# Cross-attention and feed-forward block: normalised rows transposed in 32x32 blocks on VectorE and moved by SBUF-to-SBUF DMAs

## The chip, the cores and the metric

One core of one Trainium2 chip. The metric is device time in microseconds (us) of one execution, the median of several runs.

## What is computed

The reference, cut to what matters. x is (4, 2048, 512), the context (4, 128, 384), all in float32.

```python
x = x + xattn(layernorm(x), ctx, w_q, b_q, w_k, b_k, w_v, b_v, w_o, b_o)   # 16 heads of 32
n = layernorm(x)
real = n @ cos(theta + theta_noise)        # 512 x 512
imag = n @ sin(phi + phi_noise)
x = x + sqrt(real * real + imag * imag)
```

In xattn the queries are q = n @ w_q + b_q; each head's scores q k' / sqrt(32) go over 128 context rows, through a softmax, times v; the heads side by side are multiplied with w_o, plus b_o.

## The kernel before

**Tiles and steps.** The 8192 rows are cut into NT = 32 tiles of T = 256 rows (two halves of 128, index w). Five tiles are in work at a time. `steps` runs c from -2 to 34, and in step s each engine works on tile `t1` = s+2 (first layer norm and its transposition), `q_tile` = s+1 (queries and row maxima of the scores), s (scores, exponentials, values), `x2_tile` = s-1 (output projection, residual, second layer norm and its transposition), `ffn` = s-2 (feed-forward) and `done` = s-3 (square root, last addition, store). One loop body per engine is written out by hand, and each engine and the DMA queue of SyncE (SP) run their instructions strictly in that order, held back only by semaphores.

**Products.** Weights and activations are each kept as a high part (rounded to float32r) and a rest, and `product3` (L852) adds three matmuls per 128 rows of contraction: high x high, high x rest, rest x high. So each tile needs its normalised rows transposed and split: `xt1` for the queries, `xt2` for the feed-forward.

**The transposition before.** VectorE's `normalise` (L621) writes `xn[:, part]` (part 0 the first layer norm, part 1 the second). TensorE's `transposes` (L945) turns it, 128x128 at a time, against `ident` into PSUM: 8 transposes per tile and part, 2 x 256 rows into two banks. ScalarE's `transposed_hi` (L501) copies each bank into the high part, and VectorE's `transposed_lo` (L664) writes bank minus high part into the rest. The first norm's eight run near the end of a step (`row_transposes`, L957, called at L1064); of the second norm's, `second_transposes(0)` (four, L1038) runs after the queries and `second_transposes(1)` (four, L1048) after the first half of the maxima scores.

**Order of a step on TensorE (from L1009):** `scores(0)` (waits for `negmax_ready`), `output_projection(0)` and `(1)`, `values(0)`, `scores(1)`, `queries(0)` and `(1)` (wait for VectorE's residual, `x2_ready`), `second_transposes(0)`, `values(1)` (waits for `att_done`), `scores_for_max(0)`, `second_transposes(1)`, `feed_forward(ffn, 0)` and `(1)`, `scores_for_max(1)` (waits for VectorE's `maxima(0)`), `feed_forward(ffn, 2)`, `row_transposes`, `maxima_transposes` (waits for VectorE's `maxima(1)`), `feed_forward(ffn, 3)`.

**Order of a step on VectorE (from L810):** `x_stats`, `add_squares(done, 1)`, `normalise` of t1, then `residual_and_first_half` (two residual additions on the output projection's banks with their statistics, `attended_a(0)`, `normalise` of x2_tile, `attended_b(0)`, `attended_c(0)`, `attended_split(0)`), `query_lo(0)` and `(1)`, `transposed_lo` for xt2, `maxima(0)`, the attended chain of half 1, `maxima(1)`, `add_squares(ffn, 0)`, `transposed_lo` for xt1. ScalarE starts a step with a square, four `exps` and the square root of `done` between two table loads. POOL adds the bias row (`add_bias`, L388) after `normalise` of t1, then the final result (L424).

**The DMA queue of SP** stores one tile and loads one per step (L318): the store waits for `result_ready`, the load for the store of the tile that had its buffer.

## Time and profile before

| What | Value |
|---|---|
| median of 3 runs | 1111.39 us (1110.19 to 1111.49) |
| the profiled execution, its own time | 1111.65 us |
| its span in the profile | 1109.9 us |
| TensorE (PE) busy | 1072.0 us, 97% of the span |
| weight loads (PEld) busy | 844.1 us, 76% |
| VectorE (DVE) busy | 759.3 us, 68% |
| ScalarE (ACT) busy | 552.2 us, 50% |
| GpSimd (POOL) busy | 269.6 us, 24% |
| mean granted TensorE clock, share of full | 0.985 |
| DMA | 44.20 MB, mean 40 GB/s |

The span runs from the first to the last instruction of one execution; the 1.75 us between it and that execution's own time lie around it. A busy share is an average over the whole span. Whether an engine sets the time is read from the chain of waits (the work that ended last, followed back from the last instruction) and from the idle time ahead of single instructions, with what ended it.

### The profile page before, as it was taken

The numbers are of one execution on the slowest core, as the hardware profiler recorded it, in microseconds if no ns is written. First come the engines' busy times: TensorE is split into PE (matmuls) and PEld (weight loads), VectorE is DVE, ScalarE is ACT, GpSimd is POOL, SyncE is SP. The second block draws the span as 40 slices with busy tenths as digits, with TensorE's granted clock in tenths as the row PEclk, the third lists the DMA queues.
The fourth block names the chain that finished last, engine by engine and source line by source line (L and its number), as shares of the span: only waits on it lengthen the run. The fifth ranks groups of instructions, "written<-read, shape, count | busy, mean of one in ns | idle before, by whom it ended". The sixth has DMA issues, their size and how long they took to land.

```text
span 1109.9 us, 22888 instructions
## 1 busy us (share of the span) xinstructions
PE 1072.0 (97%) x9596; PEld 844.1 (76%) x9596; DVE 759.3 (68%) x1203; ACT 552.2 (50%) x929; POOL 269.6 (24%) x303
## 2 busy tenths in 40 slices
PE   6977899999999999999999999999999999999997
PEld 3656687878778787877878787787878778787875
DVE  5998766767766676776667677666767766675651
ACT  4644455544455554545555454555545455554432
POOL 5464122221122222112222211222221122221020
PEclk9988999999999999999999999999999999999999
DMA  9100011100111110011111001111100111100000
GB/s 346 50 13 19 20 39 39 39 9 32 39 39 39 39 39 10 30 40 39 40 39 39 11 30 39 39 39 39 36 14 29 39 40 39 39 20 16 6 39 38
DMA packets 15542, 44.20 MB, mean 40 GB/s; under 512 B 2512, under 2 KB 3024, under 8 KB 15440
## 3 DMA queue, kind: packets, MB, share of 16 engines
q1 hardware_dynamic: 15440, 42.74, 10.6%
q8 instruction: 76, 1.25, 0.5%
q14 instruction: 26, 0.21, 0.1%
HBM read 25.96 MB, written 16.78 MB: 39 GB/s over the span
## 4 chain that ended last, share of the span: by engine, by line
PE 93%; DVE 3%; POOL 1%; issue 1%; DMA 1%; ACT 0%; SPq 0%; POOLq 0%
PE bank L856 66%; PE bank L913 11%; PE bank L902 6%; PE bank L949 5%; PE bank L932 3%; DMA xres<-n_L_ffn_theta_noise_dram 1%; PE bank L965 1%; DVE xn L623 1%; PE bank L871 1%; DVE rowmax L650 1%; PE bank L878 0%; POOL sq_real L372 0%; DVE xres L592 0%; DVE xt L667 0%; POOL angle_part L370 0%
## 5 line engine op out<-in xcount | busy, mean ns | idle before, releaser
L856 PE MATMUL bank<-wsin,xt 128*128 128x512 f32 x768 | 194.6, 402 | 0.5 <-DVE xt L667 0.5
L856 PE MATMUL bank<-wo,att_t 128*128 128x512 f32 x768 | 191.2, 404 | 0.7 <-DVE att_t L699 0.7
L856 PE MATMUL bank<-xt,wq 128*128 128x256 f32 x1536 | 189.3, 282 | 0.0
L856 PE MATMUL bank<-wcos,xt 128*128 128x512 f32 x768 | 187.0, 398 | 1.5 <-issue 0.8
L856 PEld LDWEIGHTS bank<-xt,wq 128*128 128x128 f32 x1536 | 182.5, 188 | 4.7 <-issue 0.5
L384 POOL TENSOR_TENSOR vareps<-meanvar,eps 128x2 f32<-128x2 f32 x64 | 20.6, 323 | 678.8 <-DVE meanvar L631 678.8
L856 PEld LDWEIGHTS bank<-wo,att_t 128*128 128x128 f32 x768 | 143.9, 191 | 37.9 <-issue 0.9
L856 PEld LDWEIGHTS bank<-wcos,xt 128*128 128x128 f32 x768 | 141.8, 188 | 34.6 <-issue 1.2
L856 PEld LDWEIGHTS bank<-wsin,xt 128*128 128x128 f32 x768 | 139.6, 188 | 32.2 <-issue 0.7
L650 DVE TENSOR_REDUCE rowmax<-bank 128x16 f32<-128x2048 f32 x64 | 146.1, 2283 | 3.0 <-PE bank L932 3.0
L667 DVE TENSOR_TENSOR xt<-bank,xt 128x512 fp32r<-128x512 f32 x128 | 85.1, 686 | 84.1 <-ACT xt L504 84.1
L477 ACT ACTIVATE probs<-bank 128x512 f32<-128x512 f32 x256 | 131.6, 600 | 22.0 <-PE bank L902 22.0
L504 ACT ACTIVATE xt<-bank 128x512 fp32r<-128x512 f32 x128 | 73.0, 598 | 85.8 <-PE bank L949 85.8
L493 ACT ACTIVATE sq_imag<-bank 128x512 f32<-128x512 f32 x64 | 38.2, 598 | 140.8 <-PE bank L856 138.4
L424 POOL TENSOR_TENSOR xres<-xres,sq_real 128x512 f32<-128x512 f32 x62 | 78.5, 1291 | 88.5 <-ACT sq_real L532 88.5
L511 ACT ACTIVATE qt<-bank,bq_col 128x256 fp32r<-128x256 f32 x128 | 53.7, 471 | 92.2 <-PE bank L856 92.2
L643 DVE TENSOR_TENSOR xres<-bank,xres 128x512 f32<-128x512 f32 x64 | 44.2, 691 | 71.1 <-PE bank L856 71.1
L493 ACT ACTIVATE sq_real<-bank 128x512 f32<-128x512 f32 x64 | 38.3, 598 | 108.6 <-PE bank L856 108.6
L675 DVE SCALAR_TENSOR_TENSOR qt<-bank,bq_col,qt 128x256 fp32r<-128x256 f32 x128 | 55.6, 478 | 49.2 <-ACT qt L511 49.2
L391 POOL TENSOR_TENSOR xres<-xres,bo_row 128x512 f32<-128x512 f32 x64 | 81.7, 1297 | 30.6 <-DVE xn L623 30.6
L623 DVE TENSOR_SCALAR xn<-xres,meanvar,rstd 128x512 f32<-128x512 f32 x128 | 71.2, 578 | 24.3 <-POOL rstd L386 24.3
L913 PE MATMUL bank<-probs,v_sb 128*32 128x256 f32 x1024 | 81.5, 390 | 2.3 <-ACT probs L477 2.3
(118 smaller groups left out, 1312.6 us busy)
## 6 DMA issues: line engine op xcount, KB each, us to landing
xres<-in_x_dram SPq DMA_DIRECT2D x32, 512.0 KB, 3.4
out_dram<-xres SPq DMA_DIRECT2D x31, 512.0 KB, 2.6
probs<-in_L_xattn_w_q_dram SPq DMA_DIRECT2D x1, 1024.0 KB, 8.9
probs<-in_ctx_dram SPq DMA_DIRECT2D x1, 768.0 KB, 4.7
v_sb<-in_L_xattn_w_k_dram SPq DMA_DIRECT2D x1, 768.0 KB, 6.3
xres<-in_L_ffn_theta_dram SPq DMA_DIRECT2D x2, 256.0 KB, 7.6
xres<-n_L_ffn_theta_noise_dram SPq DMA_DIRECT2D x2, 256.0 KB, 7.8
probs<-in_L_ffn_theta_dram SPq DMA_DIRECT2D x2, 256.0 KB, 6.1
```

Of the source, the lines that this page charges most:

```text
L391: last = pool.tensor_tensor(xres[:, tile.slot, w], xres[:, tile.slot, w], bo_row[:], ALU.add)
L424: pool.tensor_tensor(xres[:, done.slot, w], xres[:, done.slot, w], sq_real[:, done.parity, w], ALU.add).then_inc(result_ready, 1)
L477: act.activation(probs[:, h, j].rearrange("p i t -> p (i t)"), bank[:, HEAD_BANK + j], ACT.Exp, scale=SCALE).then_inc(exp_done, 1)
L493: act.activation(sq_real[:, tile.parity, u] if u < SUB else sq_imag[:], bank[:, FFN_BANK[u], :], ACT.Square).then_inc(sq_done, 1)
L504: act.activation(xt[:, 0, 2 * k:2 * k + 2].rearrange("p f t -> p (f t)"), bank[:, banks[k], :], ACT.Copy).then_inc(ready, 1)
L623: last = dve.tensor_scalar(xn[:, part, w], xres[:, tile.slot, w], meanvar[:, r, 0:1], rstd[:, r:r + 1], ALU.subtract, ALU.mult)
L650: dve.tensor_reduce(rowmax[:, w].rearrange("p (j e) -> p j e", j=HG)[:, :, 0:NG], bank[:, HEAD_BANK:HEAD_BANK + HG].rearrange("p j (g k) - ...
L667: dve.tensor_tensor(xt[:, 1, 2 * k:2 * k + 2].rearrange("p f t -> p (f t)"), bank[:, banks[k], :], xt[:, 0, 2 * k:2 * k + 2].rearrange("p ...
L675: last = dve.scalar_tensor_tensor(qt[:, 1, g], bank[:, Q_BANK[k], T * i:T * (i + 1)], bq_col[:, g:g + 1], qt[:, 0, g].bitcast(F32), ALU.ad ...
L856: last = pe.matmul(out_, left(a, f), right(b, f), start=(f == 0 and n == 0), stop=(f == FT - 1 and n == 2))
L902: last = pe.matmul(bank[:, HEAD_BANK + j, T * i:T * (i + 1)], left, right, start=(n == 0), stop=(n == 3), tile_position=(HD * j, 0))
L913: last = pe.matmul(bank[HD * j:HD * (j + 1), VALUES_BANK + i, T * part:T * (part + 1)], ones[:] if part else v_sb[:, s.batch, HD * n:HD * ...
```

## The change

For most tiles TensorE no longer transposes the normalised rows. VectorE's `transpose_blocks` turns every 32x32 block of `xn[:, part]` in place of its own partitions and writes them to a staging tile (`stage`, which is the `angles` tile, free once the weights are made). That takes two instructions per tile and part. SP's `move_blocks` then issues 16 DMAs of 32 partitions x 256 floats (32 KB) each, which bring block row i, block column j from partitions 32i to partitions 32j, back into `xn[:, part]` (`moved`). ScalarE's `moved_hi` copies the 128x1024 floats into the high part with one instruction, and VectorE's `moved_lo` writes the rest with one. The first norm is done so for tiles 5 to 31 (27 tiles, `rows1_moved`), the second for tiles 2 to 30 (29 tiles, `rows2_moved`); the others stay on TensorE.

In a step, `transpose_blocks(0)` follows `normalise` of t1, and the first norm's split stands where it stood, at the end. `transpose_blocks(1)` stands where `transposed_lo` for xt2 stood, and the second norm's split moves to the next step: on ScalarE after the four `exps` at its start, on VectorE ahead of the residual.

```diff
+FIRST_MOVED_1 = 5
+FIRST_MOVED_2 = 2
+BLOCK = 32
+BLOCKS = P // BLOCK
+MOVED = 16 * BLOCKS * BLOCKS
...
+        stage = [angles[:, 2 * part:2 * part + 2].rearrange("p w d -> p (w d)") for part in range(2)]
+        moved = [xn[:, part].rearrange("p w d -> p (w d)") for part in range(2)]
...
+                def move_blocks(part, landed):
+                    columns = BLOCKS * FT * SUB * BLOCK // BLOCKS
+                    for i in range(BLOCKS):
+                        for j in range(BLOCKS):
+                            sp.dma_start(moved[part][BLOCK * j:BLOCK * (j + 1), columns * i:columns * (i + 1)],
+                                         stage[part][BLOCK * i:BLOCK * (i + 1), columns * j:columns * (j + 1)]).then_inc(landed, 16)
+
+                if rows1_moved(t1):
+                    sp.wait_ge(blocks1_ready, t1.c - FIRST_MOVED_1 + 1)
+                    move_blocks(0, rows1_in)
                 if done.exists and not is_step(done, NT - 1):
                     wait(sp, result_ready, done, SUB, SUB)
                     sp.dma_start(out_tiles[done.batch, done.chunk], xres[:, done.slot]).then_inc(out_stored[done.slot], 16)
...
                     load_x(load)
+                if rows2_moved(x2_tile):
+                    sp.wait_ge(blocks2_ready, x2_tile.c - FIRST_MOVED_2 + 1)
+                    move_blocks(1, rows2_in)
...
+                def moved_hi(xt, part, landed, n, ready):
+                    act.wait_ge(landed, MOVED * n)
+                    act.activation(xt[:, 0].rearrange("p f (w i a) -> p (f w) i a", w=SUB, a=BLOCK),
+                                   moved[part].rearrange("p (i g a) -> p g i a", i=BLOCKS, a=BLOCK),
+                                   ACT.Copy).then_inc(ready, 2)
...
+                if rows2_moved(ffn):
+                    wait(act, ffn_mm, ffn + -2, 2 * SUB, 2 * SUB)
+                    moved_hi(xt2[:, ffn.parity], 1, rows2_in, ffn.c - FIRST_MOVED_2 + 1, xt2_hi)
...
+                if rows1_moved(t1):
+                    wait(act, q_mm, q_tile, 2, 2)
+                    moved_hi(xt1, 0, rows1_in, t1.c - FIRST_MOVED_1 + 1, xt1_hi)
...
+                def transpose_blocks(part, ready):
+                    for w in range(SUB):
+                        last = dve.transpose(stage[part].rearrange("p (j f w a) -> p f j w a", j=BLOCKS, f=FT, w=SUB)[:, :, :, w],
+                                             xn[:, part, w].rearrange("p (f j a) -> p f j a", f=FT, j=BLOCKS))
+                    last.then_inc(ready, 1)
...
-                    wait(dve, tr1_mm, t1, 2, 0)
+                    wait(dve, xt1_ready, t1, 2, 0)
                     normalise(t1, 0, 0, xn1_ready)
                     normalise(t1, 0, 1, xn1_ready)
+                if rows1_moved(t1):
...
+                        dve.wait_ge(rows1_in, MOVED * n)
+                    wait(dve, xn1_ready, t1, 1, 1)
+                    transpose_blocks(0, blocks1_ready)
+                if rows2_moved(ffn):
+                    moved_lo(xt2[:, ffn.parity], 1, ffn, xt2_hi, xt2_ready)
                 residual_and_first_half()
...
-                if t1.exists and not is_step(s, 0) and not is_step(s, 1):
+                if t1.exists and not rows1_moved(t1) and not is_step(s, 0) and not is_step(s, 1):
                     wait(pe, att_done, s, HALVES, HALVES)
                     row_transposes(t1)
```

Both `second_transposes` calls on TensorE get `and not rows2_moved(x2_tile)` in the same way, `feed_forward` waits for `q_ready` (its banks are those of the queries) where it waited for `xt2_ready` of x2_tile, and `moved_lo` is `moved_hi`'s counterpart on VectorE (one subtraction of the high part from `moved`).

**How the instructions move.** TensorE, from the end of `values(1)` to the next step's `scores(0)`, before:

```order
L913 MATMUL bank<-probs,ones 32x256 x4
L932 MATMUL bank<-kt,qt 128x128 x16
L949 MATMUL bank<-ident,xn 128x128 x4
L856 MATMUL bank<-wcos,xt 128x512 x24
L932 MATMUL bank<-kt,qt 128x128 x16
L856 MATMUL bank<-wsin,xt 128x512 x12
L949 MATMUL bank<-ident,xn 128x128 x8
L965 MATMUL bank<-ident,rowmax 128x128 x2
L856 MATMUL bank<-wsin,xt 128x512 x12
L902 MATMUL bank<-qt,kt 128x256 x12
```

The same stretch of the changed kernel (its own line numbers: L1000 are the values, L1019 the maxima scores, L943 the products, L1052 the maxima transposes, L989 the scores):

```order
L1000 MATMUL bank<-probs,ones 32x256 x4
L1019 MATMUL bank<-kt,qt 128x128 x16
L943 MATMUL bank<-wcos,xt 128x512 x24
L1019 MATMUL bank<-kt,qt 128x128 x16
L943 MATMUL bank<-wsin,xt 128x512 x12
L1052 MATMUL bank<-ident,rowmax 128x128 x2
L943 MATMUL bank<-wsin,xt 128x512 x12
L989 MATMUL bank<-qt,kt 128x256 x12
```

Twelve transposes are gone here (four more between the queries and `values(1)`), and the eight that stood between `feed_forward(ffn, 2)` and the transposes of the maxima have nothing in their place.

VectorE, from `query_lo(1)` to the end of a step, before:

```order
L675 SCALAR_TENSOR_TENSOR qt<-bank,bq_col,qt 128x256 [waits q_hi]
L675 SCALAR_TENSOR_TENSOR qt<-bank,bq_col,qt 128x256
L667 TENSOR_TENSOR xt<-bank,xt 128x512 [waits xt2_hi] x2
L650 TENSOR_REDUCE rowmax<-bank 128x4x4 [waits smax_mm]
L683 TENSOR_TENSOR att<-bank,rden 128x512 [waits att_ready,rden_ready]
L687 SCALAR_TENSOR_TENSOR rden<-att,rden 128x512 [waits newton_a]
L691 SCALAR_TENSOR_TENSOR att<-bank,rden 128x512 [waits newton_b]
L697 CAST att_t<-att 128x512 [waits wo_mm,att_done]
L699 TENSOR_TENSOR att_t<-att,att_t 128x512 [waits att_hi]
L650 TENSOR_REDUCE rowmax<-bank 128x4x4 [waits smax_mm]
L656 TENSOR_TENSOR sq_real<-sq_real,sq_imag 128x512 [waits sq_done]
L667 TENSOR_TENSOR xt<-bank,xt 128x512 [waits xt1_hi] x2
```

The same engine in the changed kernel, from the `normalise` of t1 to the first residual, and then from `query_lo(1)` to the first of the maxima:

```order
L677 TENSOR_SCALAR xn<-xres,meanvar,rstd 128x512 [waits xt1_ready,rstd1_ready]
L677 TENSOR_SCALAR xn<-xres,meanvar,rstd 128x512
L727 STREAM_TRANSPOSE angles<-xn 128x4x4x32 [waits xn1_ready,rows1_in]
L727 STREAM_TRANSPOSE angles<-xn 128x4x4x32
L733 TENSOR_TENSOR xt<-xn,xt 128x1024 [waits xt2_hi]
L697 TENSOR_TENSOR xres<-bank,xres 128x512 [waits wo_mm,xb_ready]
...
L742 SCALAR_TENSOR_TENSOR qt<-bank,bq_col,qt 128x256 [waits q_hi]
L742 SCALAR_TENSOR_TENSOR qt<-bank,bq_col,qt 128x256
L727 STREAM_TRANSPOSE angles<-xn 128x4x4x32 [waits xn2_ready,rows2_in]
L727 STREAM_TRANSPOSE angles<-xn 128x4x4x32
L704 TENSOR_REDUCE rowmax<-bank 128x4x4 [waits smax_mm]
```

Three instructions now stand between `normalise` of t1 and the residual, and ahead of `maxima(0)` two block transposes stand where two subtractions stood that waited for ScalarE.

SP's queue over one step of the changed kernel, which before held only the store and the load:

```order
L350 DMA xn<-angles 32x256 [waits blocks1_ready]
L350 DMA xn<-angles 32x256 x15
L358 DMA out_dram<-xres 128x1024 [waits result_ready]
L312 DMA xres<-in_x_dram 128x1024 [waits out_stored4]
L350 DMA xn<-angles 32x256 [waits blocks2_ready]
L350 DMA xn<-angles 32x256 x15
```

The first 16 stand ahead of the store, the other 16 behind the load.

## Rows read from the trace of the kernel before

**Rows 1.** The page, section 4: the chain that ended last.

```profile
PE 93%; DVE 3%; POOL 1%; issue 1%; DMA 1%; ACT 0%; SPq 0%; POOLq 0%
```

**Rows 2.** The chain of waits, 400 to 440 us: start, length, what.

```profile
417.50 0.44 PE bank L949 x4
...
420.40 0.59 PE bank L949 x4
...
430.17 0.87 PE bank L949 x8
```

**Rows 3.** Busy time in two stretches: length, then busy (count) for PE, PEld, DVE, ACT, POOL.

```profile
499.86:532.22 32.36, 32.36 (x302) 25.78 (x298) 22.39 (x37) 16.50 (x28) 7.10 (x9) 1.00 0.10 34
...
1016.47:1048.05 31.58, 31.58 (x292) 24.83 (x292) 18.78 (x28) 15.42 (x26) 3.42 (x4) 1.00 0.05 18
```

**Rows 4.** The timeline, weight loads of two steps: start, length, [idle before].

```profile
505.66 0.16 PEld L913 LDWEIGHTS bank<-probs,v_sb 128*32 128x32 f32 x8 [0.37 <-issue]
...
508.68 5.70 PEld L856 LDWEIGHTS bank<-xt,wq 128*128 128x128 f32 x48
...
514.94 0.16 PEld L913 LDWEIGHTS bank<-probs,v_sb 128*32 128x32 f32 x8 [0.17 <-issue]
...
559.22 1.03 PEld L949 LDWEIGHTS bank<-ident,xn 128*128 128x128 f32 x8
...
560.22 0.25 PEld L965 LDWEIGHTS bank<-ident,rowmax 128*128 128x128 f32 x2
```

**Rows 5.** Groups of instructions by line and shape: busy us, mean ns of one.

```profile
L667 DVE TENSOR_TENSOR xt<-bank,xt 128x512 fp32r<-128x512 f32 x128 | 85.1, 686 | 84.1 <-ACT xt L504 84.1
...
L532 ACT ACTIVATE sq_real<-sq_real 128x1024 f32<-128x1024 f32 x31 | 32.9, 1061 | 1.2 <-DVE sq_real L656 0.8
L697 DVE CAST att_t<-att 128x512 fp32r<-128x512 f32 x64 | 28.7, 448 | 2.2
...
L599 DVE TENSOR_TENSOR wq<-probs,wq 128x2048 fp32r<-128x2048 f32 x1 | 2.3, 2275 | 0.0
```

**Rows 6.** The timeline, second half of the step that begins at 531.07.

```profile
547.85 0.88 DVE L675 SCALAR_TENSOR_TENSOR qt<-bank,bq_col,qt 128x256 fp32r<-128x256 f32 x2 [1.75 <-ACT qt L511]
...
551.70 2.28 DVE L650 TENSOR_REDUCE rowmax<-bank 128x16 f32<-128x2048 f32 x1
...
555.95 0.67 PE L932 MATMUL bank<-kt,qt 32*128 32x128 f32 x16
...
557.13 2.28 DVE L650 TENSOR_REDUCE rowmax<-bank 128x16 f32<-128x2048 f32 x1
```

**Rows 7.** The timeline, first half of that step (`scores(0)` begins at 531.07).

```profile
532.35 2.07 ACT L477 ACTIVATE probs<-bank 128x512 f32<-128x512 f32 x4 [0.57 <-PE bank L902]
...
534.57 2.55 POOL L391 TENSOR_TENSOR xres<-xres,bo_row 128x512 f32<-128x512 f32 x2 [1.12 <-DVE xn L623]
535.40 0.69 DVE L643 TENSOR_TENSOR xres<-bank,xres 128x512 f32<-128x512 f32 x1 [0.91 <-PE bank L856]
...
541.32 0.69 DVE L683 TENSOR_TENSOR att<-bank,rden 128x512 f32<-128x512 f32 x1 [1.48 <-ACT rden L485]
...
543.43 0.68 DVE L691 SCALAR_TENSOR_TENSOR att<-bank,rden 128x512 f32<-128x512 f32 x1
...
547.30 0.64 PE L913 MATMUL bank<-probs,v_sb 128*32 128x256 f32 x8
```

**Rows 8.** The timeline near the start, where VectorE and POOL meet.

```profile
63.91 2.68 POOL L391 TENSOR_TENSOR xres<-xres,bo_row 128x512 f32<-128x512 f32 x2
63.98 2.90 DVE L623 TENSOR_SCALAR xn<-xres,meanvar,rstd 128x512 f32<-128x512 f32 x2
```

**Rows 9.** The timeline of SP's queue: start, time the issue took.

```profile
12.34 0.43 SPq L287 DMA_DIRECT2D xres<-in_x_dram  x1
...
17.20 1.33 SPq L282 DMA_DIRECT2D angles<-in_L_ffn_phi_noise_dram  x1
```

**Rows 10.** DMA issues: KB each, median us from issue to landing.

```profile
out_dram<-xres SPq DMA_DIRECT2D x31, 512.0 KB, 2.6
```

More of the change, by code:

```diff
@@ L250, in xattn_ffn @@
         x2_ready = sem("x2_ready")
+        blocks1_ready = sem("blocks1_ready")
+        blocks2_ready = sem("blocks2_ready")
+        rows1_in = sem("rows1_in")
+        rows2_in = sem("rows2_in")
         tr2_mm = sem("tr2_mm")
@@ L318, in step @@
             def step(s):
-                done, load = s + -3, s + 3
+                done, load, t1, x2_tile = s + -3, s + 3, s + 2, s + -1
+                def move_blocks(part, landed):
[7 more added lines that the diff above has]
+                    move_blocks(0, rows1_in)
                 if done.exists and not is_step(done, NT - 1):
@@ L502, in transposed_hi @@
                     for k in range(2):
-                        wait(act, done, tile, 2, k + 1)
+                        if is_step(tile, NT - 1):
+                            act.wait_ge(done, 2 * FIRST_MOVED_2 + k + 1)
+                        else:
+                            wait(act, done, tile, 2, k + 1)
                         act.activation(xt[:, 0, 2 * k:2 * k + 2].rearrange("p f t -> p (f t)"), bank[:, banks[k], :],
                                        ACT.Copy).then_inc(ready, 1)
+                def moved_hi(xt, part, landed, n, ready):
[3 more added lines that the diff above has]
+                                   ACT.Copy).then_inc(ready, 2)
                 def query_hi(k):
@@ L549, in step @@
                     square(ffn, 1)
-                if x2_tile.exists:
+                if x2_tile.exists and not rows2_moved(x2_tile):
                     transposed_hi(x2_tile, xt2[:, x2_tile.parity], TR2_BANK, tr2_mm, xt2_hi)
@@ L571, in step @@
                     act.activation(negmax[:], bank[:, MAXT_BANK, 0:T], ACT.Copy, scale=-1.0).then_inc(negmax_ready, 1)
-                if t1.exists and not is_step(s, 0) and not is_step(s, 1):
+                if rows1_moved(t1):
+                    wait(act, q_mm, q_tile, 2, 2)
+                    moved_hi(xt1, 0, rows1_in, t1.c - FIRST_MOVED_1 + 1, xt1_hi)
+                elif t1.exists and not is_step(s, 0) and not is_step(s, 1):
                     transposed_hi(t1, xt1, TR1_BANK, tr1_mm, xt1_hi)
@@ L669, in transposed_lo, with moved_lo @@
                                           ALU.subtract).then_inc(ready, 1)
+                def transpose_blocks(part, ready):
[3 more added lines that the diff above has]
+                    last.then_inc(ready, 1)
+                def moved_lo(xt, part, tile, hi_done, ready):
+                    wait(dve, hi_done, tile, 2, 2)
+                    dve.tensor_tensor(xt[:, 1].rearrange("p f (w i a) -> p (f w) i a", w=SUB, a=BLOCK),
+                                      moved[part].rearrange("p (i g a) -> p g i a", i=BLOCKS, a=BLOCK),
+                                      xt[:, 0].rearrange("p f (w i a) -> p (f w) i a", w=SUB, a=BLOCK).bitcast(F32),
+                                      ALU.subtract).then_inc(ready, 2)
                 def query_lo(k):
@@ L789, in residual_and_first_half @@
                         wait(dve, rstd2_ready, x2_tile, 1, 1)
-                        wait(dve, tr2_mm, x2_tile, 2, 0)
+                        wait(dve, xt2_ready, x2_tile, 2, 0)
                         normalise(x2_tile, 1, 0, xn2_ready)
@@ L827, in step @@
                     query_lo(1)
-                if x2_tile.exists:
+                if rows2_moved(x2_tile):
+                    n = x2_tile.c - FIRST_MOVED_2
+                    if n == 0:
+                        dve.wait_ge(trig_lo, ANGLE_TILES)
+                    else:
+                        dve.wait_ge(rows2_in, MOVED * n)
+                    wait(dve, xn2_ready, x2_tile, 1, 1)
+                    transpose_blocks(1, blocks2_ready)
+                if x2_tile.exists and not rows2_moved(x2_tile):
                     transposed_lo(x2_tile, xt2[:, x2_tile.parity], TR2_BANK, xt2_hi, xt2_ready)
@@ L981, in first_feed_forwards @@
                     if q_tile.exists:
-                        wait(pe, xt2_ready, x2_tile, 2, 1)
+                        wait(pe, q_ready, q_tile, 2, 1)
+                        if not rows2_moved(x2_tile):
+                            wait(pe, xt2_ready, x2_tile, 2, 1)
                     wait(pe, xt2_ready, ffn, 2, 2)
@@ L985, in first_feed_forwards @@
                     if q_tile.exists:
-                        wait(pe, xt2_ready, x2_tile, 2, 2)
+                        wait(pe, q_ready, q_tile, 2, 2)
+                        if not rows2_moved(x2_tile):
+                            wait(pe, xt2_ready, x2_tile, 2, 2)
                     feed_forward(ffn, 1)
@@ L1025, in step @@
                         pe.wait_ge(v_ready, NB)
-                    wait(pe, xt1_ready, q_tile, 2, 2)
+                    wait(pe, att_done, s, HALVES, 0)
+                    if not rows1_moved(q_tile):
+                        wait(pe, xt1_ready, q_tile, 2, 2)
                     values(0)
@@ L1036, in step @@
                     first_feed_forwards()
-                if x2_tile.exists:
+                if x2_tile.exists and not rows2_moved(x2_tile):
                     second_transposes(0)
@@ L1046, in step @@
                     scores_for_max(0)
-                if x2_tile.exists:
+                if x2_tile.exists and not rows2_moved(x2_tile):
                     second_transposes(1)
@@ L1056, in step @@
                     wait(pe, sq_done, ffn, 2 * SUB, 1)
-                    wait(pe, xt2_ready, x2_tile, 2, 1)
+                    if not rows2_moved(x2_tile):
+                        wait(pe, xt2_ready, x2_tile, 2, 1)
                     feed_forward(ffn, 2)
@@ L1061, in step @@
                     k_product(1)
-                if t1.exists and not is_step(s, 0) and not is_step(s, 1):
+                if t1.exists and not rows1_moved(t1) and not is_step(s, 0) and not is_step(s, 1):
                     wait(pe, att_done, s, HALVES, HALVES)
@@ L1071, in step @@
                     wait(pe, sq_done, ffn, 2 * SUB, 2)
-                    wait(pe, xt2_ready, x2_tile, 2, 2)
+                    if not rows2_moved(x2_tile):
+                        wait(pe, xt2_ready, x2_tile, 2, 2)
                     feed_forward(ffn, 3)
```

12 lines of the change are left out of this document (11 added, 1 removed).

## The prediction

> **What bounds the kernel now.** I read the chain of waits first. TensorE is 93% of it [rows 1], so a microsecond that leaves TensorE's own sequence shortens the run, if nothing else comes up in its place. Inside one step the chain lists the transposes as links of their own: 0.44 us for the first four of the second norm, 0.59 us for the other four, 0.87 us for the first norm's eight [rows 2]. Busy time by stretch confirms the bound: a whole step lasts 32.36 us and PE is busy in all of it, VectorE (DVE) in 22.39 us, ScalarE (ACT) in 16.50 us, POOL in 7.10 us [rows 3]. The other engines have room in sum. Whether they have it at the right place is read from the timeline, engine by engine, and SP's queue comes last, as the change loads it most.
>
> **What TensorE is spared.** Three figures bound the first norm's eight transposes. The chain has them at 0.87 us [rows 2]. Their weight loads hold the next load back by 1.00 us (559.22 to 560.22) [rows 4]. And one step of the kernel before has no first norm to transpose (t1 would be tile 32): it lasts 31.58 us against 32.36, so 0.78 us less [rows 3]. There TensorE came to the maxima transposes before VectorE was ready. I take 0.87, with 0.78 and 1.00 as ends. For the second norm the chain has 0.44 + 0.59 = 1.03 us [rows 2]. But the stretch between queries and values keeps a gap of its own: the loads of the queries end at 514.38 and those of the values start at 514.94, while after the output projection the values start 0.37 us behind the last load [rows 4]. By that the first four are worth only 514.94 - 514.38 - 0.37 = 0.19 us, and with 0.44 for the other four, the smaller link of two equal groups, the low end is 0.63. I take 0.83, the middle. Twenty-seven tiles of the first norm and 29 of the second give 27 x 0.87 + 29 x 0.83 = 23.5 + 24.1 = 47.6 us; the low ends give 27 x 0.78 + 29 x 0.63 = 39.3, the high ones 27 x 1.00 + 29 x 1.03 = 56.9.
>
> **What VectorE and ScalarE get.** Out go per tile and part two subtractions from PSUM of 686 ns; in come one subtraction of 1024 columns and two block transposes. ScalarE swaps two copies for one of 1024 columns, 1.06 us by the square root of the same shape [rows 5]. The subtraction: 512 columns take 686 ns, 2048 take 2275 ns [rows 5], so 1024 take about 1.2 us. No row shows a block transpose. Its low end is the plain 512-column cast, 448 ns, its high end the 1.45 us that a `normalise` took while POOL worked beside it (2.90 us for two) [rows 5, 8]. I take 0.69, the 512-column instruction that makes one element per cycle, which most of this engine's 512-column work is near. That is 2.8 us of block transposes and 2.4 of subtractions per step for 2.7 us of subtractions now: 22.4 becomes 24.8 us of a step of 32.36 - 0.87 - 0.83 = 30.7, so the sum fits.
>
> Where it stands matters more. **Second half of a step.** `query_lo(1)` ends at 548.73 and `maxima(0)` starts only at 551.70, behind two subtractions that wait for ScalarE [rows 6]. With two block transposes of 0.69 in that place it starts at 550.1, 1.6 us sooner, and the attended chain behind it, without idle time up to 557.13, ends at 555.5. The maxima scores of half 1 start at 555.95 now [rows 6], 0.83 sooner without the transposes, and are done 0.7 us later, at 555.8. So `maxima(1)` waits for TensorE, not for the chain, starts 0.7 us behind those scores' start (1.18 before) and ends 3.0 to 3.1 us behind it. TensorE, with the eight transposes gone, wants it 559.22 - 555.95 = 3.27 us behind [rows 4, 6]. That is the cover: 0.3 us on the one side and 0.2 us on the other. Where it is gone, each step pays 2 x (t - 0.91) us for a block transpose of t us.
>
> **First half.** `scores(0)` comes 0.87 us sooner after the work behind `feed_forward(ffn, 2)`, and the first norm's split waits for a whole copy instead of a half, some 0.3 us; so relative to `scores(0)` `normalise` of t1 ends 1.2 us later, near 535.7 where POOL, which waits for it, began at 534.57 [rows 7]. Two block transposes end at 537.1. The subtraction of 1.2 us behind them meets POOL's `add_bias`; `normalise` beside the same POOL line took 1.45 us apiece [rows 8], 0.9 more than the other 512-column work above, so I allow 2.15 us and reach 539.2. The residual, now at 535.40, ends its first addition at 539.9 and its two additions, two statistics (each about 0.7) and their aggregation near 542.2, where `attended_a(0)` had started at 541.32 after 1.48 us of idle time [rows 7]. So half 0 comes about 1 us late. Who waits: `queries(0)`, at 508.68 one step before and so at 541.04 here [rows 3, 4], for the first addition; and `values(1)`, at 547.30 less 0.4, for the attended product, which ends at 544.11 [rows 7]: 2.8 us of cover. I cost this at nothing; with t = 1.45 it comes 2.5 us late and the cover just holds.
>
> **SP's queue.** Each step adds 32 DMA issues. Back to back one issue took 0.43 us, with transfers piled up 1.33 us [rows 9]; I take 0.48, near the former, since these transfers are an eighth of those that piled up. The first 16 begin at 537.1 and are issued at 544.8, have landed by 547.4 and are wanted near 560, at the step's end. The store then goes, takes 2.6 us to land [rows 10], and the load behind it goes by 548.3, for a tile read a step later. The second 16 begin when `transpose_blocks(1)` is done, at 550.1, end at 557.8 and have landed near 560.4. ScalarE wants them after its `exps`, which end at 534.42 [rows 7], 3.35 us into a step, so at 561.7 + 3.35 = 565.1. Cover 4.7 us. Written for x us an issue: 6.0 + 32x + 2 x 0.43 + 2 x 2.6 must be no more than 34.0, so up to x = 0.68 nothing is late; and 32x + 0.86 + 2.6 fills a step of 32.36 at x = 0.90. In the last steps tile 30 has less cover: 0 to 2 us, left in the range.
>
> The Trainium skill speaks against this part of the change: "DMA: Bandwidth & Descriptors", section Rules for kernel authors, wants many small transfers coalesced, since under 64 KB one pays mostly overhead, and its section Bandwidth has 0.95 us for 64 KB. By an estimate from that page 16 transfers of 32 KB would take some 13 to 15 us where I have 7.7, which is x = 0.81 to 0.94, and the sum would be 1093 to 1147 by rivals 3 and 2 below. And "VectorE: DVE Perf Modes", section The three transpose paths, has 311 ns for 128x128 of two-byte data, in 32x32 blocks only; four such are an estimate of 1.24 us for t, and the formula above would then take back 0.66 us a step, 19 us in all. No row of this case shows either.
>
> **The sum.** The profiled execution took 1111.65 us (span 1109.9 and 1.75 around it; the median of the runs is 1111.39, 0.3 lower, which I neglect). 1111.65 - 47.6 = 1064.0 us.
>
> **Rivals.**
> 1. *VectorE late for the maxima.* The block transpose costs more than 0.91 us, or a wait on its own semaphores adds as much. For it: no row shows the operation, and there is only 0.5 us of cover in all. Against: what goes from that place also cost 1.4 us and its waits. At t = 1.45 the price is 1.08 us a step, 29 steps: 1064 + 31 = 1095; at t = 1.2 it is 0.58 and 1081.
> 2. *SP's queue becomes the bound, slower than before.* From x = 0.90 us per issue or per transfer on, a step lasts 32x + 3.5 us whatever TensorE does, and is longer than before. For it: issues of 1.33 us were seen with the queue full. Against: those stood behind 256 KB transfers, these are 32 KB. At x = 1.0 a step is 35.5 us, 3.1 more than now, over 29 steps: 1111 + 91 = 1202; at 0.94, 1.2 more and 1147.
> 3. *The queue is late but not full.* With x between 0.68 and 0.90 the second norm's rows land late. At x = 0.8 that is 37.7 against 34.0, 3.7 us late, of which some 1.7 are covered; of the other 2 us TensorE feels half, since a longer step also gives the queue more time. One us a step is 1064 + 29 = 1093.
> 4. *The transposes leave, the time stays.* TensorE's gaps refill: the values wait for the array, the maxima for VectorE. For it: the low ends above are such gaps. Against: the step without a first norm did run 0.78 us shorter [rows 3]. It gives 1109 to 1113.
>
> **How the numbers follow.** The forecast 0.67; rival 1 0.17 (faster than before, up to 1095); rival 2 0.10; rival 3 0.03, still faster; rival 4 0.03. So faster 0.87, same 0.03, slower 0.10; 0.2% is 2.2 us, about what a measurement of this kernel can tell from none. The forecast's own range is 1111.65 - 56.9 = 1054.8 to 1111.65 - 39.3 = 1072.4, plus 2 us at the tail. To hold 8 in 10 it reaches into rival 1, up to t = 1.36: 1055 to 1090.
>
> **What the profile of the changed kernel would show.** A whole step of 30.5 to 30.9 us with PE busy throughout; the group of the transposes down to 8 x 8 = 64 matmuls. Block transposes near 0.7 us. No wait of TensorE for `rowmax` over 0.2 us. SP's issues near 0.48 us, none of ScalarE's copies of `xn` idle behind a DMA. The forecast is wrong if TensorE waits each step for VectorE (rival 1), if ScalarE's copy stands idle behind DMAs (rival 3, and with a step over 32.4 us rival 2), or if steps keep 32 us with no such wait (rival 4).

## The result and the profile after

| | before | after |
|---|---|---|
| median of 4 runs each, same chip | 1111.44 us (1110.19 to 1111.57) | 1068.51 us (1067.56 to 1068.84) |
| ratio, 95% interval | | 0.9615 [0.9602, 0.9628] |
| the profiled execution, its span | | 1067.56 us, 1065.6 us |
| mean granted TensorE clock | | 0.985 |

The change takes off 3.85%, 42.9 us by the medians. The profiled executions differ by 1111.65 - 1067.56 = 44.1 us, where 47.6 were forecast.

The page of the changed kernel: busy time by engine, what the DMAs moved, and, section 4, the chain that ended last.

```profile
PE 1028.2 (96%) x9148; PEld 799.8 (75%) x9148; DVE 823.0 (77%) x1259; ACT 547.9 (51%) x873; POOL 295.9 (28%) x303
...
DMA packets 58554, 73.62 MB, mean 69 GB/s; under 512 B 16848, under 2 KB 46032, under 8 KB 58448
...
PE 90%; DVE 4%; issue 1%; POOL 1%; SPq 1%; DMA 1%; ACT 1%; POOLq 0%; ACTq 0%; DVEq 0%
```

TensorE still sets the time, 90% of the chain for 93% [rows 1]. Its busy time fell by 43.8 us, VectorE's rose by 63.7. POOL's rose by 26.3 us though the change gives it nothing to do, and SP's queue and a DMA now stand in the chain. All three come back below.

The costs of the new instructions: the page's groups (busy us, mean ns of one, idle time before them and its releaser), and its DMA section (KB each, us to landing).

```profile
L430 POOL TENSOR_TENSOR xres<-xres,bo_row 128x512 f32<-128x512 f32 x64 | 108.7, 1721 | 30.6 <-DVE xn L677 30.6
...
L733 DVE TENSOR_TENSOR xt<-xn,xt 128x1024 fp32r<-128x1024 f32 x56 | 67.5, 1205 | 25.4 <-ACT xt L551 25.4
...
xn<-angles SPq DMA_DIRECT2D x896, 32.0 KB, 1.8
```

And one line by itself, the block transposes: durations in ns, min/median/max.

```profile
L727 DVE STREAM_TRANSPOSE angles<-xn x112: 667/685/712, 144.2 to 1016.3; 128x512 f32<-128x512 f32 x112
```

A block transpose of 128x512 floats takes 0.69 us, the 1024-column subtraction 1.2 us, both as taken. One issue on SP takes 0.59 us, not 0.48 (below).

**A whole step on TensorE**, from the timeline (start, length, then what; L943 products, L1000 values, L1019 maxima scores, L1052 maxima transposes, L989 scores):

```profile
502.92 0.67 PE L1019 MATMUL bank<-kt,qt 32*128 32x128 f32 x16
503.51 3.06 PE L943 MATMUL bank<-wsin,xt 128*128 128x512 f32 x12
506.42 0.38 PE L1052 MATMUL bank<-ident,rowmax 128*128 128x128 f32 x2
506.55 3.05 PE L943 MATMUL bank<-wsin,xt 128*128 128x512 f32 x12
509.53 0.63 PE L989 MATMUL bank<-qt,kt 32*128 32x256 f32 x12
...
519.50 5.97 PE L943 MATMUL bank<-xt,wq 128*128 128x256 f32 x48
525.40 0.64 PE L1000 MATMUL bank<-probs,v_sb 128*32 128x256 f32 x8
...
527.27 0.67 PE L1019 MATMUL bank<-kt,qt 32*128 32x128 f32 x16
527.87 5.87 PE L943 MATMUL bank<-wcos,xt 128*128 128x512 f32 x24
```

The next step's scores begin at 540.27, so this one lasts 30.75 us: 1.61 less than the 32.36 of [rows 3], where 1.70 were forecast. Over the 28 steps from scores to scores (142.75 to 1048.05 before, 140.64 to 1001.47 now) the mean is 32.33 and 30.74. The 1.61 can be taken apart. From the maxima scores of half 1 to the next scores it is 6.61 us, 7.48 before: the first norm's eight are worth their whole 0.87. From the queries to the values it is 5.90 us, 6.26 before: 0.36. From the maxima scores of half 0 to the feed-forward it is 0.60 us for 0.98: 0.37 or 0.38. The second norm's eight are worth 0.73 to 0.74, not 0.83. No line has an idle time before it.

**VectorE at the maxima** of the same step, the line that decided rival 1:

```profile
501.98 0.43 DVE L764 CAST att_t<-att 128x512 fp32r<-128x512 f32 x1
502.44 0.69 DVE L766 TENSOR_TENSOR att_t<-att,att_t 128x512 fp32r<-128x512 f32 x1
...
503.64 2.29 DVE L704 TENSOR_REDUCE rowmax<-bank 128x16 f32<-128x2048 f32 x1 [0.50 <-PE bank L1019]
```

`maxima(1)` begins 0.72 us behind its scores (502.92) and has waited 0.50 us for TensorE; it ends 3.0 us behind them. TensorE's transposes of the maxima start 3.50 us behind.

**SP's queue**, the timeline of the second half of a step (start, time that the group of issues took):

```profile
523.41 2.49 SPq L350 DMA_DIRECT2D xn<-angles  x4
525.95 0.58 SPq L358 DMA_DIRECT2D out_dram<-xres  x1
530.11 0.34 SPq L312 DMA_DIRECT2D xres<-in_x_dram  x1
530.49 10.33 SPq L350 DMA_DIRECT2D xn<-angles  x16
```

Four issues take 2.49 us and sixteen 10.33, so one begins about every 0.63 us. The load waits until 530.11 for the store issued at 525.95. The second norm's blocks were ready at 528.5, but their moves start only at 530.49, end at 540.82 and land about 1.8 us later, at 542.6. ScalarE's copy begins at 543.48, as soon as its `exps` are done: 0.9 us of cover, where the forecast had 4.7.

**The end.** The chain of waits from the last step (the first and the last of the 15 issues that it lists, and what follows):

```profile
1016.96 0.51 SPq L350
...
1025.95 0.59 SPq L350
1026.55 0.04 issue
1026.59 1.88 DMA xn<-angles
...
1028.58 1.07 ACT xt L551
...
1030.88 0.69 DVE xres L697
...
1032.99 7.40 PE bank L943 x24
```

Tile 30's rows are on the chain: 10.2 us for their 16 issues, the landing, ScalarE's copy, VectorE's subtraction and only then the residual for which the feed-forward's banks wait. TensorE's timeline shows what that costs, and the windows (length; busy PE, PEld, DVE, ACT, POOL; then the granted clock) what it drags behind it.

```profile
1024.81 5.76 PE L943 MATMUL bank<-wo,att_t 128*128 128x512 f32 x24
1032.99 7.39 PE L943 MATMUL bank<-wcos,xt 128*128 128x512 f32 x24 [2.41 <-DVE xres L697]
```

```profile
1031.00:1033.00 2.00, 0.01 (x1) 0.04 (x1) 1.93 (x4) 1.01 (x1) 0.92 (x1) 1.00 0.00 0
1033.00:1035.00 2.00, 2.00 (x6) 1.61 (x7) 0.86 (x3) 0.00 (x0) 1.92 (x4) 0.65 0.00 0
1035.00:1037.00 2.00, 2.00 (x6) 1.51 (x6) 1.01 (x2) 0.00 (x0) 0.52 (x1) 0.50 0.65 262
1037.00:1041.00 4.00, 3.81 (x19) 2.89 (x17) 0.00 (x0) 1.19 (x3) 0.00 (x0) 1.00 0.00 0
```

TensorE stands still for 2.41 us, in the kernel before 0.83. Then the granted clock is 0.65 and 0.50 of full, the lower of its two levels (1.2 GHz), until about 1037, and 24 matmuls take 7.39 us for 5.84 before. Together 1.58 + 1.55 = 3.1 us at the end.

**The account.** Scores of tile 31 come 1048.05 - 1001.47 = 46.6 us sooner. Of these 44.5 arose in the 28 steps, and 2.1 were there at the first of them. This head start is no work of the change: it goes with a higher clock in the first 30 us (mean 1.00 for 0.94 in the trace of before), and a second profile of the same changed kernel (experiment 9) has 0.94 there, reaches the first moved step at 142.72 and still gives (1003.62 - 142.72) / 28 = 30.75 us a step. So the 44.1 us hold some 2 us of luck. The end takes some 2.5 back, and 44.1 remain.

### The profile page after: what moved, and what is told of

It is laid out like the page before. It is cut to its first block, busy times and chain, and to the rows that moved or that the text cites. A ratio compares the mean times of both kernels' runs of the same rounds, so it can differ in the third digit from the quotient of the medians.

```text
span 1065.6 us, 22916 instructions
## 1 busy us (share of the span) xinstructions
PE 1028.2 (96%) x9148; PEld 799.8 (75%) x9148; DVE 823.0 (77%) x1259; ACT 547.9 (51%) x873; POOL 295.9 (28%) x303
## 3 DMA queue, kind: packets, MB, share of 16 engines
q8 instruction: 72, 1.18, 0.4%
## 4 chain that ended last, share of the span: by engine, by line
PE 90%; DVE 4%; issue 1%; POOL 1%; SPq 1%; DMA 1%; ACT 1%; POOLq 0%; ACTq 0%; DVEq 0%
PE bank L943 68%; PE bank L1000 11%; PE bank L989 7%; PE bank L1019 3%; SPq L350 1%; DVE rowmax L704 1%; DVE xn L677 1%; DMA xres<-n_L_ffn_theta_noise_dram 1%; PE bank L1052 1%; PE bank L1036 1%; PE bank L958 0%; POOL sq_real L411 0%; DVE xres L646 0%; DVE probs L646 0%; DVE xt L721 0%
## 5 line engine op out<-in xcount | busy, mean ns | idle before, releaser
L943 PE MATMUL bank<-wsin,xt 128*128 128x512 f32 x768 | 193.9, 402 | 0.5 <-DVE xt L721 0.5
L943 PE MATMUL bank<-wcos,xt 128*128 128x512 f32 x768 | 189.3, 402 | 3.1 <-DVE xres L697 2.4
L943 PE MATMUL bank<-wo,att_t 128*128 128x512 f32 x768 | 190.9, 404 | 0.7 <-DVE att_t L766 0.7
L943 PE MATMUL bank<-xt,wq 128*128 128x256 f32 x1536 | 190.9, 283 | 0.0
L943 PEld LDWEIGHTS bank<-xt,wq 128*128 128x128 f32 x1536 | 184.2, 188 | 4.8 <-issue 0.5
L943 PEld LDWEIGHTS bank<-wo,att_t 128*128 128x128 f32 x768 | 143.7, 191 | 37.8 <-issue 0.9
L943 PEld LDWEIGHTS bank<-wcos,xt 128*128 128x128 f32 x768 | 142.8, 189 | 38.7 <-issue 2.8
L943 PEld LDWEIGHTS bank<-wsin,xt 128*128 128x128 f32 x768 | 139.5, 188 | 32.7 <-issue 1.1
L430 POOL TENSOR_TENSOR xres<-xres,bo_row 128x512 f32<-128x512 f32 x64 | 108.7, 1721 | 30.6 <-DVE xn L677 30.6
L733 DVE TENSOR_TENSOR xt<-xn,xt 128x1024 fp32r<-128x1024 f32 x56 | 67.5, 1205 | 25.4 <-ACT xt L551 25.4
L710 DVE TENSOR_TENSOR sq_real<-sq_real,sq_imag 128x512 f32<-128x512 f32 x64 | 43.4, 678 | 56.0 <-ACT sq_imag L532 56.0
L1000 PE MATMUL bank<-probs,v_sb 128*32 128x256 f32 x1024 | 81.8, 391 | 2.3 <-ACT probs L516 2.3
L1000 PE MATMUL bank<-probs,ones 128*32 128x256 f32 x1024 | 80.2, 385 | 0.0
```

The lines of the kernel that those rows point to most:

```text
L430: last = pool.tensor_tensor(xres[:, tile.slot, w], xres[:, tile.slot, w], bo_row[:], ALU.add)
L733: dve.tensor_tensor(xt[:, 1].rearrange("p f (w i a) -> p (f w) i a", w=SUB, a=BLOCK), moved[part].rearrange("p (i g a) -> p g i a", i=BLOC ...
L943: last = pe.matmul(out_, left(a, f), right(b, f), start=(f == 0 and n == 0), stop=(f == FT - 1 and n == 2))
L1000: last = pe.matmul(bank[HD * j:HD * (j + 1), VALUES_BANK + i, T * part:T * (part + 1)], ones[:] if part else v_sb[:, s.batch, HD * n:HD * ...
```

## The experiments

Experiments made together share their runs of the kernel before.

**1. Only the first norm moved.** The second norm's rows stay on TensorE. The count of tiles that went through the array before a given one replaces the constant, here and in 2 to 4.

```diff
 def rows2_moved(t):
...
-    return FIRST_MOVED_2 <= t.c < NT - 1
+    return False
...
-                        if is_step(tile, NT - 1):
-                            act.wait_ge(done, 2 * FIRST_MOVED_2 + k + 1)
-                        else:
-                            wait(act, done, tile, 2, k + 1)
+                        act.wait_ge(done, 2 * ahead(tile, done) + k + 1)
```

> Only the first norm's 27 tiles are moved in blocks; the second norm stays on TensorE as before. Theory A (each norm's saving is its own and they add): a step 0.87 us shorter than 32.36, 27 times, so 23.5 us less than before, near 1088 us, and no loss in the last steps. Rival B (the two are worth something only together, as gaps refill): within 5 us of before, and most of the 43 us would need both.

Measured: 1089.44 us (1088.11 to 1090.89), ratio 0.9801 [0.9774, 0.9828], 21.5 us less than the kernel before beside it. TensorE's timeline:

```profile
515.30 0.67 PE L1020 MATMUL bank<-kt,qt 32*128 32x128 f32 x16
...
518.82 0.44 PE L1053 MATMUL bank<-ident,rowmax 128*128 128x128 f32 x2
519.01 1.19 PE L944 MATMUL bank<-wsin,xt 128*128 128x512 f32 x4
```

The last products start 3.71 us behind the maxima scores, 3.63 in the changed kernel. So moved alone, the first norm is worth 0.79 us a step, the low end (the 0.78 of the step without a first norm, [rows 3]): the two subtractions for xt2 still stand ahead of `maxima(0)` and VectorE is late. The full 0.87 needs the second norm's part of the change as well. 27 x 0.79 = 21.3, and 21.5 were measured.

**2. Only the second norm moved** (`rows1_moved` returns False).

> Only the second norm's 29 tiles are moved; the first norm stays on TensorE. Theory A: a step 0.73 us shorter (0.36 before the values of half 1, 0.37 before the feed-forward), so about 21 us less than before, less 2 to 3 us in the last steps where tile 30 waits for its DMAs: 1091 to 1094 us. Rival C (the low end of the prediction, 0.63 a step, 0.19 of it before the values): a step of 31.73 and 1094 to 1097 us.

Measured: 1091.28 us (1090.26 to 1093.09), ratio 0.9819 [0.9792, 0.9846], 19.7 us less. 29 x 0.73 = 21.2. At the end TensorE idles 2.19 us for the residual, 1.4 more than the 0.83 of before, and the 24 matmuls behind take 7.38 us, 1.5 more, which leaves 18.3; the profiled execution took 18.6 less than that of before. The two halves add up to 41.2 of the whole change's 42.9 us; each has an interval of about 3 us either way, so that small interaction isn't shown by the times, only by the trace above.

**3. No rows moved**, with all of the change's other edits (the waits, the feed-forward's wait for `q_ready`, the subtraction's place).

> The changed kernel's code with no tile moved at all; what is left are the changed waits and the changed wait of VectorE. Theory A: a step of 32.36 us and 1111.4 us, as before, so that the 2 us that the changed kernel's profile is ahead at the first moved step are chance of one execution. Rival D: the changed waits are worth those 2 us, and this runs in 1109.4 us.

Measured: 1112.19 us (1109.28 to 1114.53, 10 runs), ratio 1.0002 [0.9986, 1.0019]. So the gain comes from moving the transposes and from nothing else in the edit.

**4. The tail: tile 30 back on TensorE.**

```diff
-    return FIRST_MOVED_2 <= t.c < NT - 1
+    return FIRST_MOVED_2 <= t.c < NT - 2
```

> As the changed kernel, but tile 30's second norm is transposed on TensorE again. Theory E (the last steps lose 2.4 us of TensorE waiting for VectorE, itself behind the DMAs of tile 30, and 1.55 us more as TensorE's clock falls to half for some 3 us after that idle time, against 0.8 us of idle time before): this one gets back about 3.1 us and pays 0.7 for the eight transposes, near 1066 us, with no stretch of halved clock there. Rival F (the clock and the wait are hidden behind the tail of the other engines): 1068.5 to 1069.2.

Measured: 1065.82 us (1065.39 to 1068.28), ratio 0.9593 [0.9566, 0.9619]. In its timeline the wait and the slow matmuls are gone:

```profile
1032.21 5.84 PE L944 MATMUL bank<-wcos,xt 128*128 128x512 f32 x24 [0.83 <-issue]
```

The difference to the changed kernel is about what its interval can tell, so 9 to 11 repeat it with five rounds.

**5. Twice the block transposes.** Each pair runs twice, with a wait for the first pair between; 1.4 us more on VectorE ahead of `maxima(0)`, and 1.4 ahead of the residual.

```diff
                 def transpose_blocks(part, ready):
+                    dve_extra[0] += 1
+                    for w in range(SUB):
+                        last = dve.transpose(stage[part].rearrange("p (j f w a) -> p f j w a", j=BLOCKS, f=FT, w=SUB)[:, :, :, w],
+                                             xn[:, part, w].rearrange("p (f j a) -> p f j a", f=FT, j=BLOCKS))
+                    last.then_inc(extra_done, 1)
+                    dve.wait_ge(extra_done, dve_extra[0])
```

> Every block transpose is done twice (a second pair with a wait between), so one costs in effect 2 x 0.69 us. Theory G (VectorE has 0.9 us of cover ahead of the maxima transposes, read from the changed kernel's profile: the second maxima end 1.0 us before TensorE wants them, counted with the chain's 0.5 us of idle time): about 0.7 us more a step, 1085 to 1092 us, with TensorE waiting for rowmax. The prediction's formula 2 x (t - 0.91) gives 0.94 a step and 1096. Rival H (23% of VectorE is idle, so it absorbs 2.8 us a step): 1068.5.

Measured: 1079.74 us (1078.53 to 1080.25), ratio 0.9704 [0.9682, 0.9726]. TensorE's chain share falls to 60% and VectorE's rises to 29%: rival 1's mechanism exists. Its price is a third of the formula's. TensorE and VectorE of one step:

```profile
508.64 0.67 PE L1027 MATMUL bank<-kt,qt 32*128 32x128 f32 x16
...
512.45 0.44 PE L1060 MATMUL bank<-ident,rowmax 128*128 128x128 f32 x2
```

```profile
509.50 0.69 DVE L774 TENSOR_TENSOR att_t<-att,att_t 128x512 fp32r<-128x512 f32 x1
510.11 2.28 DVE L706 TENSOR_REDUCE rowmax<-bank 128x16 f32<-128x2048 f32 x1
```

`maxima(1)` starts 1.47 us behind its scores for 0.72, with no idle time before it: the 0.50 us of idle time is used up, and 0.75 of the 1.4 us arrive. The transposes of the maxima start 3.81 behind them for 3.50: of the 0.75 us TensorE feels 0.31, and (1012.66 - 142.87) / 28 = 31.06 us a step, 0.32 above 30.74, says the same. So the cover was 0.5 + 0.4 us, where the forecast had 0.3 + 0.2, and the formula at t = 1.37 gives 0.92 us a step for 0.32. Neither theory had it: the cost is there, in between. (28 x 0.32 is 9.0 of the 11.2 us by which the medians differ; 1.3 more arose at the end, where TensorE idles 3.75 us for 2.41.)

**6. and 7. More issues, the same bytes.** The first 4 (experiment 6) or 8 (experiment 7) transfers of a part are cut into two of 16 KB: 40 or 48 issues a step for 32.

```diff
-MOVED = 16 * BLOCKS * BLOCKS
+SPLIT = 4
+MOVED = 16 * (BLOCKS * BLOCKS + SPLIT)
...
+                            pieces = 2 if BLOCKS * i + j < SPLIT else 1
+                            c = columns // pieces
+                            for n in range(pieces):
```

> Four of the 16 transfers per part are cut in two, so 40 issues a step instead of 32, same bytes. At 0.63 us an issue the queue carries 25.4 us of issues and some 4 to 5 us of store, load and waiting for the store: 30 of 30.75 us. Theory I (a late queue costs only what ScalarE's and VectorE's cover of some 2.3 us does not take): 0.3 to 1 us a step, 1075 to 1095 us. Rival J (the queue counts only when it fills a step): 1068.5 to 1070.

> Eight of the 16 transfers per part are cut in two: 48 issues a step, same bytes. Theory I and the prediction's rival of a full queue: 48 x 0.63 + 4.5 = 34.9 us a step whatever TensorE does, so 4.1 x 29 = 120 us more, near 1188 us and slower than before. Rival K (the DMA engines merge small transfers and what counts is bytes): below 1080.

Measured: 1076.37 us (1074.69 to 1077.67), ratio 0.9675 [0.9654, 0.9697], for 40 issues; 1197.05 us (1195.55 to 1199.1), ratio 1.0762 [1.074, 1.0785], for 48. With 40, ScalarE's copies wait for the DMAs, as the list of waits says (total us, times, longest):

```profile
ACT xt L555 <- DMA xn<-angles: 80.1, 28, 5.3
```

With 48, SP's queue never rests; its timeline:

```profile
553.53 0.33 SPq L313 DMA_DIRECT2D xres<-in_x_dram  x1
553.91 32.13 SPq L354 DMA_DIRECT2D xn<-angles  x48
586.08 0.58 SPq L362 DMA_DIRECT2D out_dram<-xres  x1
588.96 0.34 SPq L313 DMA_DIRECT2D xres<-in_x_dram  x1
589.34 10.82 SPq L354 DMA_DIRECT2D xn<-angles  x16
```

48 issues in 32.13 us are 0.67 each, and from one train to the next it is 35.4 us, the length of a step. That is rival 2 at work: 70% of that kernel's chain is SP's queue. And 40 issues fill 40 x 0.634 + 4.6 = 30.0 of a step of 30.8 us, where 4.6 is the store, its landing and the load (525.90 to 530.49 above). Pieces of 16 and 32 KB have the same median issue of 591 ns, so the price is the issue's, not the bytes'. The surprise is experiment 6: ScalarE's copy waits 2.9 us in the mean in every step, and this costs a step only 0.14 us ((1005.64 - 140.82) / 28 = 30.89 for 30.74). In the changed kernel the first residual addition ends at 516.80 and the queries that need it start at 519.50, so 2.7 us of lateness are covered there; another 3 us arose at the end, where TensorE idled 4.73 us. Rival 3's price of half a microsecond for each late one was too high.

**8. The load behind the second train.** In SP's order `load_x` comes after `move_blocks(1, ...)`, so that the second norm's moves needn't wait for the store.

```diff
-                if load.c > 3 and load.exists:
-                    load_x(load)
                 if rows2_moved(x2_tile):
...
                     move_blocks(1, rows2_in)
+                if load.c > 3 and load.exists:
+                    load_x(load)
```

> In SP's queue the load of the next tile stands behind the second norm's 16 transfers instead of ahead, so these no longer wait for the store to land. Theory I: the second norm's rows land some 2 us sooner in each step, but nothing on TensorE waited for them, so the whole steps keep 30.75 us and the time stays within 1 us of 1068.5. Rival L (the queue is late in each step and feeds into the time): 2 to 10 us less.

Measured: 1091.03 us (1088.15 to 1093.23), ratio 0.9806 [0.9781, 0.9832]: 22.5 us worse than the changed kernel, which no theory had. VectorE's timeline has the reason:

```profile
524.41 1.29 DVE L691 BATCH_NORM_STATS2 stats<-xres 128x6 f32<-128x512 f32 x2 [2.43 <-DMA xres<-in_x_dram]
```

The load now goes at 520.78, and `x_stats` reads its tile at the head of the next step: 27 such waits, 86.8 us. TensorE in turn waits for the residual in 18 places, 14.7 us, and a step lasts (1025.56 - 142.49) / 28 = 31.54 us for 30.74. In the changed kernel that load goes at 530.11, and `x_stats` of the step after begins at 540.42, so there are 10.3 us from issue to use, of which the landing takes 3.6. The forecast passed over this with "a tile read a step later"; it is the next step's first VectorE work. The experiment says nothing on the rows' lateness that it was made for.

**9. to 11. The tail once more**, five rounds on one chip: the changed kernel again, tile 30 on TensorE again, and a third way. There tile 30 is moved, but its `moved_lo` stands between the two residual additions and not ahead of both, so that the banks of the first come free sooner.

```diff
                         residual(0)
+                        if is_step(ffn, NT - 2):
+                            moved_lo(xt2[:, ffn.parity], 1, ffn, xt2_hi, xt2_ready)
                         residual(1)
...
-                if rows2_moved(ffn):
+                if rows2_moved(ffn) and not is_step(ffn, NT - 2):
```

> The changed kernel itself, beside the two below on one chip: 0.9615 of before, 1068.5 us.

> Tile 30's second norm on TensorE again, as in the run before. Theory E: 2.4 us less than the changed kernel beside it. Rival F: the difference seen before was within the spread of the runs, and this one is within 1 us of it.

> As the changed kernel, tile 30 is moved in blocks too, but in the one step where it is the feed-forward tile VectorE's subtraction for it stands between the two residual additions instead of ahead of both. Theory E: what TensorE waited for there was the residual, held up on VectorE's strict order behind a subtraction that waits for DMAs; the first addition now runs while the DMAs land. TensorE's idle time ahead of that feed-forward falls from 2.4 us to about 1.1, its clock does not fall, and the run takes 2.5 to 3 us less than the changed kernel: 1065.5 to 1066, at least as good as with tile 30 on TensorE. Rival M (the DMAs themselves end the wait): no gain, 1068 to 1069.

Measured: 1069.73 us (1068.1 to 1070.13), 0.9619 [0.96, 0.9637]; 1066.55 (1066.31 to 1067.44), 0.9596 [0.9578, 0.9614]; 1066.47 (1065.7 to 1067.2), 0.9592 [0.9574, 0.961]. Both mended kernels lie 3.2 us below the changed one, with no run in common. The third's timeline:

```profile
1034.12 5.84 PE L945 MATMUL bank<-wcos,xt 128*128 128x512 f32 x24 [1.09 <-DVE xres L697]
```

TensorE idles 1.09 us and the 24 matmuls behind it take 5.84; in the changed kernel's second profile it idled 2.42 and they took 7.39 again, at a granted clock of 0.71 and 0.50. So about half of what the tail loses is the wait and half is the clock behind it, and either mend takes both away. But the length of the wait does not decide the clock. In experiment 8 TensorE idled as long at the same place, its clock stayed at 1.00, and the 24 matmuls took 5.83:

```profile
1057.07 5.83 PE L943 MATMUL bank<-wcos,xt 128*128 128x512 f32 x24 [2.40 <-DVE xres L697]
```

These two mended kernels are the fastest of this study; between them the runs see no difference.

## Why the forecast held, and where its steps missed

- **The bound and the sign.** TensorE's sequence set the time before and sets it after; the forecast time of 1064.0 us missed by 4.5, inside the range. Two terms below are enough for the 4.5 us: 2.9 of the second norm, and 2.5 to 3.2 of the tail.
- **First norm, 0.87 us taken.** 0.87 was measured (7.48 to 6.61 us). Experiment 1 shows on what it hung: VectorE early enough at the maxima, which only the second norm's part of the change gives.
- **Second norm, 0.83 us taken.** 0.73 was measured, 0.36 and 0.37 in the two places. The middle of two ends was a guess between two rows: the first four were worth more than the 0.19 that the load gap said, and the other four less than the 0.44 taken for them at the low end and much less than their own link of 0.59 in [rows 2]. This term was 29 x 0.10 = 2.9 us too large, most of the miss.
- **VectorE, t = 0.69 us.** 0.685 was measured, though the value was chosen by likeness to other instructions. The Trainium skill's "VectorE: DVE Perf Modes", section The three transpose paths, has 311 ns for 128x128 of two-byte data, from which 1.24 us for four was an estimate; the trace has 512 columns of four-byte data in 0.685, so the measurement decides, and the 19 us of that estimate did not come.
- **The cover ahead of the maxima, 0.3 + 0.2 us.** It was 0.50 + 0.4. The second part was read to the weight load of the maxima transposes (3.27 us behind the scores), but it is their matmul at 3.50 that counts: a load that comes late still fits in ahead of it. So rival 1 was dearer on paper than on the chip: its formula took 0.92 us where experiment 5 measured 0.32.
- **The first half, 2.15 us for `moved_lo` beside POOL.** It took 1.18. The slowing fell on the other engine: POOL's two `add_bias` took 3.59 us for the 2.55 of [rows 7]. That was in part luck: here the subtraction starts 0.01 us ahead of POOL's second `add_bias`, and in experiment 2, where it started in the middle of the first, it took 1.48 us (last section). `attended_a(0)` came 10.25 us behind the scores and had idled 0.65 for 1.48, so it was not late at all, where 1 us was forecast. That this half costs nothing was right with a wrong size in it.
- **SP's issue, 0.48 us taken.** 0.59 was measured, and 0.63 from one issue to the next. The step chose from loads out of DRAM [rows 9]. At 0.48 the second train would have waited only for its blocks; at 0.63 it waited for the store's landing behind the first train (530.11) with its blocks ready at 528.5, and that landing took 3.6 us for the 2.6 of [rows 10]. Sixteen issues took 10.3 us for 7.7, and 4.7 us of cover became 0.9. The prediction's own formula has that landing in it, with x = 0.68 as its limit, and by it nothing was late inside a step; but how near the limit it came was luck: four issues more a part and the copies stand waiting. The Trainium skill's rule against many small transfers ("DMA: Bandwidth & Descriptors", Rules for kernel authors) points the right way by experiments 6 and 7, although the 0.81 to 0.94 us an issue that I had worked out from its bandwidth, as an estimate, lies above the 0.63 measured.
- **The tail.** "0 to 2 us left in the range" was 2.5 to 3.2, with a part that the forecast didn't name: after the wait TensorE runs on at half clock for some 3 us, which experiment 8 shows need not happen.
- **Rival 4** has nothing for it: the gaps did not refill.

## What to carry to other kernels

Work that leaves the bounding engine is worth the gap it closes in that engine's own sequence, and comparing a stretch of the sequence that has this work with one that has not gives its price before anything is changed. When a queue gets many small DMAs, take the cost of one issue from issues of the same kind, follow the order behind each wait in it, and look at the last steps by themselves: the cover of a steady step isn't there. A transfer's cover ends at the first instruction that reads it, which can stand at the head of the next step.

## What the runs showed of the hardware

- POOL's instructions slow when VectorE's subtraction with two operands in SBUF runs beside them: `add_bias` took 1721 ns in the mean in the changed kernel, 1696 with only the second norm moved, 1299 with only the first, 1294 with none. Block transposes stand at that place in experiment 1 as well and did nothing. In experiment 5 the subtraction stands later, and the slow instruction moves with it: `add_bias` takes 1303 ns, and the first part of the final addition takes 2.14 us for 1.28. The changed kernel, then experiment 5:

```profile
515.01 1.18 DVE L733 TENSOR_TENSOR xt<-xn,xt 128x1024 fp32r<-128x1024 f32 x1
515.02 2.33 POOL L430 TENSOR_TENSOR xres<-xres,bo_row 128x512 f32<-128x512 f32 x1
...
522.17 1.18 DVE L741 TENSOR_TENSOR xt<-xn,xt 128x1024 fp32r<-128x1024 f32 x1
522.37 2.14 POOL L465 TENSOR_TENSOR xres<-xres,sq_real 128x512 f32<-128x512 f32 x1 [0.22 <-ACT sq_real L585]
```

  In both the subtraction began first and kept its 1.18 us. In experiment 2 it began 0.89 us after POOL's first `add_bias`, which kept its 1.29, and took 1.48 itself. The Trainium skill's "SBUF — State Buffer", section SBUF: two separate sides, has an exclusive lock on a port pair: whichever starts first has it for its whole instruction, and the other fully blocks. The 1.04 us more on POOL beside a subtraction of 1.18, and who was slowed in each case, agree.
- A wait of TensorE near the end was followed by a granted clock of 0.5 and some 1.55 us more for 24 matmuls when it lasted 2.41 and 2.42 us (the two profiles of the changed kernel), 2.19 (experiment 2) and 3.75 (experiment 5). It was not after 0.83 and 1.09 us, and not after 2.40 us in experiment 8. What decides it stays open.
- The issue of a DMA took 0.34 us when the queue had rested, 0.58 to 0.59 within or right behind a train of transfers from SBUF to SBUF (0.58 for the store of 512 KB too), and hardly moved with its size. What in such a train makes the next issue longer stays open; no run here separates it.
